# A four-layer graph network on one core: stored turned one-hots, wider one-hots for one degree count, and relation rows scaled on VectorE

**Profile.** One profiled execution on the slowest core, in us unless ns is written; L12 is line 12 of the kernel. 1 busy time (PEld: TensorE's weight loads), 2 busy tenths in 40 slices (PEclk: granted clock), 3 DMA queues, 4 the chain that ended last, 5 costly groups with the idle time before them and its releaser, 6 DMA issues. The chain is left out here.

```text
span 21236.3 us, 239429 instructions
## 1 busy us (share of the span) xinstructions
PE 11803.0 (56%) x93626; PEld 10378.8 (49%) x93626; DVE 7716.7 (36%) x14322; ACT 2088.9 (10%) x3871; POOL 7963.6 (38%) x6810
## 2 busy tenths in 40 slices
PE   2222226444431555555555555466666698979897
PEld 1111115333321444444444444366666597879787
DVE  5443447554441555555455555500200201010101
ACT  0000001000000222222222222100100100000000
POOL 4444554777777555555455555200000000000000
PEclk6555555555555555555555555699899899989999
DMA  9700005444442222222222222399799796989799
GB/s 356 314 1 1 1 2 137 85 92 82 82 75 37 77 75 81 77 78 66 76 75 79 78 79 75 91 239 240 165 239 240 162 369 248 365 297 369 258 353 312
DMA packets 4050812, 3252.61 MB, mean 153 GB/s; under 512 B 3170060, under 2 KB 3523616, under 8 KB 3955701
## 3 DMA queue, kind: packets, MB, share of 16 engines
q1 hardware_dynamic: 3652213, 3055.65, 46.4%
q0 software_dynamic: 397504, 181.65, 7.3%
HBM read 2004.96 MB, written 573.29 MB: 121 GB/s over the span
## 5 line engine op out<-in xcount | busy, mean ns | idle before, releaser
L723 POOL DMA_INDIRECT room<-table_hyp,pay x3328 | 3442.1, 1034 | 1114.7 <-issue 983.1
L1067 PE MATMUL pair<-room,side 128*128 128x192 bf16 x30694 | 2776.3, 252 | 828.7 <-DMA side<-mat 813.1
L1067 PE MATMUL pair<-room,onehot 128*128 128x192 bf16 x31058 | 2783.6, 250 | 507.4 <-DMA onehot<-mat 482.6
L1067 PEld LDWEIGHTS pair<-room,side 128*128 128x128 f16 x30694 | 2584.1, 100 | 984.6 <-DMA side<-mat 610.4
L987 PE MATMUL pair<-room,side 128*128 x6656 | 1403.7, 378 | 2803.7 <-issue 1624.7
L710 POOL DMA_INDIRECT mat<-sc x1664 | 2568.6, 1544 | 941.5 <-issue 481.4
L1067 PEld LDWEIGHTS pair<-room,onehot 128*128 128x128 f16 x31058 | 2584.1, 99 | 670.7 <-DMA onehot<-mat 573.3
L987 PEld LDWEIGHTS pair<-room,side 128*128 128x128 f32 x6656 | 1225.9, 276 | 3036.0 <-issue 3036.0
L752 POOL DMA_INDIRECT sc<-table_lin,heavy_idx x6 | 5.7, 950 | 6643.9 <-DMA table_lin<-room 6643.9
L2156 DVE TENSOR_REDUCE acc<-pair 128x128 f32<-128x384 f32 (+1 forms) x314 | 145.2, 524 | 5866.5 <-PE pair L1067 5866.5
L695 POOL DMA_INDIRECT payload<-room x1600 | 1555.0, 972 | 1603.1 <-DVEq L1614 1128.0
(11 more groups left out here) (430 smaller groups left out, 14727.9 us busy)
## 6 DMA issues: line engine op xcount, KB each, us to landing
mat<-xs SPq DMA_DIRECT2D x208, 1568.0 KB
onehot<-mat SPq DMA_DIRECT2D x308, 1024.0 KB, 8.0
side<-mat SPq DMA_DIRECT2D x280, 1024.0 KB, 8.0
onehot<-mat SPq DMA_DIRECT2D x264, 896.0 KB, 7.3
side<-mat SPq DMA_DIRECT2D x240, 896.0 KB, 7.3
onehot<-head_hots SPq DMA_DIRECT2D x208, 1024.0 KB
side<-mat SPq DMA_DIRECT2D x112, 768.0 KB, 6.6
onehot<-mat SPq DMA_DIRECT2D x84, 768.0 KB, 5.8
```

Of the source, the lines that this page charges most:

```text
L723: pool.indirect_dma_start(out=rows[:, h, t, :], out_offset=None, in_=table_hyp[:, :], in_offset=bass.IndirectOffsetOnAxis(ap=pay[:, h, t, ...
L1067: last = nc.tensor.matmul(banks[c // 2][:, D3 * (c % 2):D3 * (c % 2) + D3], block_, x3[:, sources[k], :], start=j + k == 0 and c % 2 == 0, ...
```

**Timings so far.**

| | us |
|---|---|
| median of 3 runs (lowest to highest) | 21377.33 (21356.53 to 21395.15) |
| the profiled execution | 21238.17 |
| its span in the trace | 21236.3 |

**Computes.**

```python
def _agg(entity_emb, relation_emb, head, tail, relation_type):
    head_emb, tail_emb = entity_emb[head], entity_emb[tail]
    rel_emb = relation_emb[relation_type]
    ricci = _l2_normalize(tail_emb + rel_emb)
    hyper_head = expmap0(head_emb)
    hyper_tail = expmap(tail_emb, hyper_head)
    hyper_rel = expmap(rel_emb, hyper_head)
    res = project(mobius_add(hyper_tail, hyper_rel))
    res = jax.nn.relu(logmap(res, hyper_head) + ricci * 1e-07)
    sums = zeros.at[head].add(res)          # per node
    return sums / clip(counts, 1)[:, None]
...
x = _layernorm(x + L0(x))     # two hops of _agg
x = _layernorm(x + L1(x))     # GRU message passing, two rounds
x = _layernorm(x + L2(x))     # two graph convolutions, divided by the degree of dst
x = _layernorm(x + L3(x))     # two graph convolutions, divided by the degree of dst
```

**Modification.** Three things change. In the preparation TensorE turns the head one-hots once, ScalarE copies them from PSUM and stores them in DRAM (`turn_hots`, `copy_hots`); in both passes the 32 transposes and 8 copies of each group are gone, and ScalarE's queue loads each part of 4 tiles (256 KB) from DRAM two ahead (`load_sel`). In the sort, the degrees of the far end are counted with one-hots of 49 and 256 values instead of 128 and 98, two columns in one matmul: 20 matmuls of 512 columns for a chunk instead of 40 of 98, with a turn of the result at the end. In the passes VectorE multiplies the relation rows by their coefficients (two operations on 128x1024 in a group), in place of GpSimd.

```diff
--- before
+++ after
...
 HI, LO = 13, 8
+WIDE = 2 * P
+WHI = NB // 2
+SUB = HC // 2
+assert 2 * WHI == NB and SUB % 2 == 0
 PARTS = 5
...
         head_hots = nc.dram_tensor("head_hots", (2 * GROUPS, P, HG * P), FP32, kind="Internal").ap()
+        head_turned = nc.dram_tensor("head_turned", (GROUPS * QG, P, 4 * P), FP32, kind="Internal").ap()
         table_hyp = nc.dram_tensor("table_hyp", (NB * P, TW), FP32, kind="Internal").ap()
...
         zeros_dram = flat_x.bitcast(FP16)[:, 0:COLS[0] * P]
-        far_hot = flat_x[0:EP, COLS[0] * P // 2:COLS[0] * P // 2 + HC * P // 2].bitcast(BF16).rearrange("p (c n) -> p c n", n=P)
+        far_hi = [far_room[:, SUB * WHI * u:SUB * WHI * u + SUB * WHI].rearrange("p (c v) -> p c v", v=WHI) for u in range(2)]
+        far_lo = [v.rearrange("p (c v) -> p c v", v=WIDE) for v in
+                  (far_room[:, 2 * SUB * WHI:2 * SUB * WHI + SUB * WIDE],
+                   flat_x[0:EP, COLS[0] * P // 2:COLS[0] * P // 2 + SUB * WIDE // 2].bitcast(BF16))]
         digit_room = flat_hot.bitcast(BF16)[0:EP, 0:2 * PC * (HI + LO)].rearrange("p (h n) -> p h n", h=2)
...
         bank = [pair[i // 2][:, 512 * (i % 2):512 * (i % 2) + 512] for i in range(8)]
-        ps_sel, ps_head = (bank[0], bank[2]), bank[3]
+        ps_heads, ps_hots = (bank[3], bank[0]), (bank[4], bank[5])
         ps_types, ps_rel = bank[0], (bank[3], bank[0])
...
         ps_own_keys = [bank[2][:, 2 * P + G * h:2 * P + G * h + G] for h in range(2)]
-        ps_degree = [bank[7][:, P * k:P * k + NB] for k in range(2)]
+        ps_degree = bank[7][:, 0:NB]
+        ps_wide_iota = bank[2][:, 0:WIDE]
+        ps_far_degree = bank[0][0:NB, 0:2 * WIDE]
+        ps_far_turned = bank[3][:, 0:NB]
         ps_total = bank[0]
...
-            def mix(m, g, h):
-
-                for u in range(2):
-                    rl = rel[h][:, half(u), 0:D]
-                    if u == 0:
-                        until(pool, S["coefficients", m], MIXES * g + 1)
-                    nc.gpsimd.tensor_tensor(rl, rl, over(EO[:, 3, half(u)], D), ALU.mult).then_inc(S["mixed", m], 1)
-
             def run_pass(m):
...
                     for h in range(2):
-                        mix(m, 2 * i + h, h)
                         gather(m, i + 1, h)
-                mix(m, GROUPS - 2, 0)
-                mix(m, GROUPS - 1, 1)
                 for h in range(2):
...
-            def degrees(k, i, h, first):
-
-                until(pe, S["key_hot", k], 2 * i + (h + 1))
-                key_, blk_ = ((key_hot, hist), (far_hot, later))[k]
+            def degrees(i, h, first):
+
+                until(pe, S["key_hot", 0], 2 * i + (h + 1))
                 for c in range(HC):
-                    last = nc.tensor.matmul(ps_degree[k], key_[:, c, :], blk_[:, h, c, :],
+                    last = nc.tensor.matmul(ps_degree, key_hot[:, c, :], hist[:, h, c, :],
                                             start=first and c == 0, stop=False, skip_group_check=True)
-                last.then_inc(S["degree_read", k], 1)
+                last.then_inc(S["degree_read", 0], 1)
+
+                for u in range(2):
+                    until(pe, S["key_hot", 1], 2 * (2 * i + h) + (u + 1))
+                    for c in range(0, SUB, 2):
+                        last = nc.tensor.matmul(ps_far_degree, far_hi[u][:, c:c + 2, :].rearrange("p c v -> p (c v)"),
+                                                far_lo[u][:, c:c + 2, :].rearrange("p c v -> p (c v)"),
+                                                start=first and u + c == 0, stop=False, skip_group_check=True)
+                    last.then_inc(S["degree_read", 1], 1)
+
+            def turn_far_degrees():
+
+                pe.wait_ge(far_counted, 1)
+                for e in range(2):
+                    for c in range(2):
+                        last = nc.tensor.matmul(ps_far_turned[:, WHI * e:WHI * e + WHI], far_kept[:, WIDE * c + P * e:WIDE * c + P * e + P],
+                                                ident[0:NB, WHI * c:WHI * c + WHI], start=c == 0, stop=c == 1, skip_group_check=True)
+                last.then_inc(far_turned, 1)
...
                 pe.wait_ge(key_made, n + 1)
-                if n >= 2:
-                    pe.wait_ge(key_copied, n - 1)
+                if n:
+                    pe.wait_ge(hots_copied, QG * n)
                 nc.tensor.transpose(ps_keys[h][0:G, 0:P], ekey[h], ident[:, :]).then_inc(key_turned, 1)
...
+            def turn_hots(n):
+
+                pe.wait_ge(key_copied, n + 1)
+                for c in range(QG):
+                    if QG * n + c > 1:
+                        pe.wait_ge(hots_copied, QG * n + c - 1)
+                    for j in range(4):
+                        t = 4 * c + j
+                        last = nc.tensor.transpose(ps_hots[c % 2][:, j * P:j * P + P],
+                                                   hot_half[t // HG][:, t % HG * P:t % HG * P + P], ident[:, :])
+                    last.then_inc(hots_turned, 1)
+
             def count_same(n):
...
                 weigh(n)
+                turn_hots(n)
                 if n:
...
             pe.wait_ge(pairs_kept, 1)
+            pe.wait_ge(hots_copied, TURNS)
             nc.tensor.transpose(ps_keys[0][:, 0:P], heavy_pairs[:, 0, :], ident[:, :]).then_inc(pairs_turned, 1)
...
-            def turn(m, i, h, q):
-                g = 2 * i + h
-
-                if q % (QG // 2) == 0:
-                    until(pe, hot_moved[h][q // (QG // 2)], 16 * i + ((m + 1) * LOADED + 16))
-                if q > 1:
-                    until(pe, sel_copied, g * QG + (m * TURNS + q - 1))
-                for j in range(4):
-                    last = nc.tensor.transpose(ps_sel[q % 2][:, j * P:j * P + P], onehot[:, h, 4 * q + j, :], ident[:, :])
-                last.then_inc(transposed, 1)
-
             def fetch(m, g, h, q):
-                until(pe, S["fetch_copied", m], g * QG + (q + 2))
-                until(pe, sel_copied, g * QG + (m * TURNS + q + 1))
+                k = g * QG + q
+                until(pe, S["fetch_copied", m], k + 1)
+                pe.wait_ge(sel_here[q % 2], 16 * ((m * TURNS + k) // 2 + 1))
                 for j in range(4):
                     b = pe.snap(regs[j], min_val=0, max_val=NB - 1)
-                    last = nc.tensor.matmul(ps_head[:, j * TW:j * TW + TW], sel_t[:, q % 2, j * P:j * P + P],
+                    last = nc.tensor.matmul(ps_heads[q % 2][:, j * TW:j * TW + TW], sel_t[:, q % 2, j * P:j * P + P],
                                             flat_tab[:, bass.ds(b * TW, TW)], start=True, stop=True)
...
-                turn(m, i, h, 0)
-                turn(m, i, h, 1)
                 for q in range(QG):
                     fetch(m, g, h, q)
-                    if q + 2 < QG:
-                        turn(m, i, h, q + 2)
...
+                    pe.wait_ge(hot_moved[h][u], 16 * (g // 2) + ((m + 1) * LOADED + 16))
                     until(pe, accumulated, 2 * g + (m * ADDED + u + 1))
...
+            def copy_hots(n):
+
+                for c in range(QG):
+                    k = QG * n + c
+                    act.wait_ge(hots_turned, k + 1)
+                    if k > 1:
+                        act.wait_ge(hots_stored[c % 2], 16 * (k // 2))
+                    nc.scalar.copy(sel_t[:, c % 2, :], ps_hots[c % 2][:, :]).then_inc(hots_copied, 1)
+                    act.wait_ge(hots_copied, k + 1)
+                    act.dma_start(head_turned[QG * group_of(n) + c], sel_t[:, c % 2, :]).then_inc(hots_stored[c % 2], 16)
+
             def run_dense(m):
...
+                def load_sel(k):
+                    act.dma_start(sel_t[:, k % 2, :], head_turned[k]).then_inc(sel_here[k % 2], 16)
+
                 def steps(g, h):
-
-                    def copy_sel(q):
-
-                        until(act, transposed, g * QG + (m * TURNS + q + 1))
-                        nc.scalar.copy(sel_t[:, q % 2, :], ps_sel[q % 2][:, :]).then_inc(sel_copied, 1)
...
                         nc.scalar.copy(head[h][:, 4 * q:4 * q + 4, :].rearrange("p a b -> p (a b)"),
-                                       ps_head[:, 0:4 * TW]).then_inc(S["fetch_copied", m], 1)
-                    copy_sel(0)
-                    copy_sel(1)
+                                       ps_heads[q % 2][:, 0:4 * TW]).then_inc(S["fetch_copied", m], 1)
                     for q in range(QG):
                         copy_fetch(q)
-                        if q + 2 < QG:
-                            copy_sel(q + 2)
+                        if QG * g + q + 2 < TURNS:
+                            load_sel(QG * g + q + 2)
                         yield
...
+                load_sel(0)
+                load_sel(1)
                 for _ in steps(0, 0):
...
                 types(n)
+                copy_hots(n)
+            for k in range(2):
+                act.wait_ge(hots_stored[k], 16 * (TURNS // 2))
             meet(act, BN["prep0"])
...
```

(60 more changed lines are left out.)

**Estimate beforehand.** The prediction took starved TensorE to bound the sort, gathers behind scaling or products the passes, and GpSimd's adds the preparation. Sum: 21377 - 600 (sort) - 100 (passes) + 60 (preparation) = 20740 us, between 20150 and 21200.

**After the run.** New time over old: 0.9753, so faster.

The changed kernel takes 20851.3 us (20838.56 to 20852.38, 3 runs) against 21377.33 us before, a ratio of 0.9753 with a 95% interval of 0.973 to 0.9775. Its profiled execution took 20838.56 us, the one of before 21238.17 us.

A forecast was written before the change was run, and what follows sets the result against it.

The forecast's parts named there:

- the passes: Hyperbolic passes: gathers start some 1.4 us earlier in a group of 64 us; -100 us for 104 groups.
- The sort: Sort: halving the far count's matmuls relieves starved TensorE, a chunk falls from about 77 to 62 us; -600 us.
- 60 matmuls are about as many as ran fast: Sort: 60 instead of 80 matmuls stand in a chunk, about as many as ran fast before the rest dribbled out.
- Scaling on VectorE: Passes: gathers stand behind VectorE's 2.35 us of products, not GpSimd's 3.77 us of scaling, and start some 1.4 us earlier.
- The added products: Passes: VectorE's two added products, 2.4 us, fall where it waits 13.26 us later anyway.
- Stored turned one-hots: Passes: turning leaves TensorE, but the fetches now wait for 256 KB loads; about equal.
- The preparation: Preparation: turning and storing fit in TensorE's idle time, except the first batch, whose 116.8 us wait grows by perhaps 60.
- The other side: Passes: loads of turned one-hots delay VectorE and ScalarE 10 us a group, sort gains only 400; 22000 us; slower 0.10.

**Why the total was right and the step that carried it was wrong.**

The forecast was 20740 us: 600 us off in the sort, 100 off in the passes, 60 more in the preparation. Measured were 20851.3 us from 21377.33, and in the traces 4 us off in the sort, 454 off in the passes, 43 more in the preparation and 16 more behind the passes. The total came out by luck: the passes gave 354 us more than forecast and covered more than half of the 596 us that the sort didn't give, and 126 of the measured 526 us stand in the medians alone, as the two traces differ by 400. The step that was to bring nearly all of it, the sort, failed.

**The cause of the gain.** It is in the two hyperbolic passes, whose 104 groups went from 64.4 to 60.0 us each (454 us in all), as VectorE, which does the arithmetic, waited 6.6 us less in each and worked 2.2 us more. Moving the scaling of the relation rows from GpSimd to VectorE, alone in the kernel before, gave 62.0 us a group and 0.989 of the time of before (0.9873 to 0.9906). The changed kernel with that scaling put back on GpSimd, which leaves the stored one-hots, gave 62.2 us and 0.9896 (0.988 to 0.9913). Each is about half, 2.3 and 2.1 us of 4.3, and they add.

**The sort (failed).** The prediction saw GpSimd wait 816.5 us for addresses while far matmuls dribbled out behind 1035.7 us of idle "issue" time, took that dribble for the cause, and expected 62 us for a chunk if it was cut. The dribble went (24.7 us are left), and a chunk still took 73 us, or 83 with the small step on the node rows (91 once), within 1 us of its time before. The dribble seems one face of a wider hold-up: while GpSimd issues its 51 us of indirect DMAs, results of TensorE can be seen late by VectorE and ScalarE. In the changed kernel the first ranking's matmul is recorded at 2150.91 for 0.67 us, and VectorE, which waits for nothing else, goes on at 2184.66:

```profile
2184.66 0.67 DVE L1632 TENSOR_TENSOR room<-pair,onehot 125x490 f32<-125x490 f32 x1 [33.18 <-remote]
```

In the kernel before this wait was 36.74 us; VectorE now comes to it 3.7 us later and goes on at the same distance from the chunk's first issue, 56.6 us where it was 56.4. The ranking therefore still ran after GpSimd's issues, not beside them, and GpSimd still stood idle for 22 us or more before every chunk. With 21 matmuls in a chunk instead of 60 the sort ended at 2721 us in place of 3154, and that wait was down to 0.20 us in a chunk while GpSimd was issuing; with 3, most chunks took GpSimd's own 51.1 us. Reasoning from "60 matmuls are about as many as ran fast" took a record of the matmuls' start for a sign that their results had arrived. Nor is there a safe number: with 21 matmuls left, 4 of the 25 chunks without a node-row step still waited 34 us for the first ranking. The Trainium skill, page Perfetto Trace Analysis, in its summary of the profiler window per engine type, says that TensorE's recorded end is an estimate and that the propagation of its semaphores isn't recorded; the 33.18 us above agree with a result that is late without a record.

What holds these results back is not shown, nor by what rule they are let go: in the kernel before and in the changed one VectorE went on 5 to 6 us after GpSimd's last issue, and in those 4 chunks 4 to 5 us ahead of it. VectorE's sharing a port of SBUF with GpSimd doesn't explain it by itself, since ScalarE was held too: with 21 matmuls left, its copy of the node rows began up to 47 us after TensorE's recorded end. The Trainium skill, page SBUF — State Buffer, section on the two separate sides, says that only VectorE and GpSimd share a port pair and that TensorE and ScalarE never wait there, which agrees. It was hardly the loading of code either, as no instruction transfer of the trace starts between 2141 and 2207, while the wait ended at 2184.7.

**Scaling on VectorE (right in kind, too small).** The prediction gave 1.4 us for gathers that no longer stand behind GpSimd's 3.77 us of scaling, and said that VectorE's two added products cost nothing. With the scaling moved alone a group gained 2.3 us. Only 0.7 of it is the step that was forecast: from VectorE's products to the first gather of the next group it takes 3.2 us instead of 3.9. The other 1.6 us are VectorE reaching its products sooner, 58.9 us after the group's first gather instead of 60.5 (medians). The added products were paid out of idle time, as forecast: with 2.2 us more of work in a group VectorE was idle for 24.5 us instead of 29.0. The largest part of that is its wait at the half one-hots (the comparison behind the products that makes the one-hots of the relation types), 1.2 us in a group instead of 10.7 (means of the first pass), some of which came back in the waits behind it. Why that wait fell so far isn't shown.

**Stored turned one-hots (failed: "about equal").** They are worth 2.1 us a group. The prediction weighed TensorE's transposes against the loads of 256 KB and saw no gain. But neither engine's time counted. With 64 small instructions put back on TensorE, which brought its work in a group to 35.7 us where it was 35.1 in the kernel before, a group took 60.4 us, and with the 8 copies put back on ScalarE 60.0, as in the changed kernel. What counted was, as far as the runs show, order. In the kernel before, ScalarE worked through two steps of the next group's fetch, in which copies wait for TensorE's turns and fetches, before it took the square root that VectorE stood waiting for. With the square root one step earlier and nothing else changed, the kernel before went from 64.4 to 62.7 us a group, and to 0.9917 of its time (0.99 to 0.9933). So this order accounts for 1.7 us, and it is of the size of what storing the one-hots gave. That both are the same microseconds is argued, as the two weren't run together; the loaded one-hots take the wait for the turns out of these two steps, and in the changed kernel VectorE's reciprocal starts without a wait:

```profile
8146.74 0.35 DVE L2045 RECIPROCAL sc<-sc 128x32 f32<-128x32 f32 x1
```

**The preparation (right, a little too large).** 60 us were forecast, on the first wait of 116.8 us, and 43 measured. That wait grew by 12.6 us only, and the three behind it by 9 to 13 each, so that GpSimd's first four waits went from 213.6 us to 257.7 together; the later batches hid the turning, the copies and the stores.

**The other side.** The feared delay from 2 MB more of loads in each group didn't come: the DMA engines had been busy for 0.27 of the passes before, and 0.02 of the stretch of a group in which the fetches run. TensorE did wait for these loads, 2602.3 us over both passes or 25 us in a group, and the groups were shorter all the same:

```profile
L1008 PE MATMUL pair<-room,side 128*128 x6656 | 1583.1, 427 | 3078.1 <-DMA side<-head_turned 2602.3
```

**What to carry to other kernels.**

A stretch of "issue" idle time on an engine is worth its length only if the engine's next result would be used sooner; look at who reads it, and at when that reader goes on, and not at where the slow instructions stand. When several engines wait for "remote" beside GpSimd's indirect DMAs, look at how much work TensorE is given beside those DMAs, because taking away a part of it may change nothing: from 80 matmuls to 60 a chunk stayed at 73 us, and with 21 most took 51 to 62. And before removing work from two engines to speed up a third, look at the order of the one that answers it: here two numbers, `AHEAD = (1, 3)`, gave 0.83% without moving any work.

**What the runs showed of the hardware that was not expected.**

- A result of TensorE was seen up to 47 us after its recorded end by VectorE and ScalarE, while GpSimd issues indirect DMAs, one in 1.27 us (the DMA queue of SyncE was held with them, up to 11 us in the passes of before). With 60 or 80 matmuls in a chunk the reader went on 5 to 6 us after the last issue; with 21 or 3, some of these waits, 34 to 36 us long, ended 4 to 8 us ahead of it. How often it happens depends on what TensorE was given: with 120 instructions in a chunk's counts the next result was 33 us late in each of the 25 chunks without a node-row step, with 42 in 4 of 25.
- An indirect DMA's issue by GpSimd took 0.94 us in most gathers of the passes, and 2.69 us for one in nearly every group, while VectorE ran its 128x2048 operations at the start of the group.
- 8 copies of 128x512 on ScalarE, 4.7 us of work in each group of 60 us and in front of answers that VectorE waits for, left the period where it was (60.0 us).
